# A convolution of 16 row tiles: from Toeplitz products over all earlier columns to blocks of 512 with a carried state

## The diff under test

The convolution of a group of 512 columns now takes only the input of its own 512 columns through a 128x512 Toeplitz table. What comes from earlier columns arrives through a state of 128 numbers (64 complex) at each border of 512 columns: `drive` products give what each block adds to the state, `hop` products with powers of the transition matrix carry it over one to six blocks, and one product with `readout` per group turns the state into 512 outputs. The setup has to make these matrices: ten squarings of a 128x128 f32 matrix, the transposed Cauchy terms, and nine doublings of the readout. Around it, the first normalisation and the scaling of x move from ScalarE to GpSimd; the second normalisation writes `act` directly, and its turn into columns is made by 32 TensorE transposes and 4 ScalarE copies instead of DMA transposes; the additions of GpSimd are gone (`BY_POOL` is empty), and VectorE adds all eight groups of every tile from the bank.

```diff
-CONVB = (0, 1, 5, 2, 3)
+OUTB = (0, 5, 1)
+STA, STB, TRB, INB = 2, 3, 4, 7
+BY_POOL = ()
--- TensorE, the loop over tiles
 for i in range(NI):
     for og in range(NOG):
-        first = 4 * og - (og % 2) * 4 if i in SHARED else 0
-        ...      # tdn / tup products of all earlier blocks, 4 of 512 columns per two groups
-        for J in range(first, 4 * og + 4):
-            e.matmul(bank[:, poff:poff + w], g.lnT[i % 2][:, J * 128:(J + 1) * 128], g.ttoep[:, roff:roff + w], ...)
-        if i in SHARED and og in (1, 3, 5):
-            ...      # the shared sums, 4 * a products of 512 columns
+        conv(i, og)
+        if og == 0:
+            hops(i)
+        if i >= 2:
+            in_scales(i - 2, i - 2, (og,))
+        if i >= 1 and 2 <= og <= 5:
+            turn_rows(i - 1, og - 2, TRB)
+        if i >= 1 and og == 6:
+            logits(i - 1, g.act[i - 1])
+    if i >= 1:
+        route_t(i - 1)
+    if i < 15:
+        drive(i + 1)
+def conv(i, og):
+    ...
+    for q in range(4):
+        J = 4 * og + q
+        mm = e.matmul(bank[:, 128 * q:512], g.lnT[i % 2][:, J * 128:(J + 1) * 128], g.ttoep[:, 0:512 - 128 * q], ...)
+    if og:
+        ...
+        mm = e.matmul(bank[:], g.state[(i + 1) % 2][:, 128 * (og - 1):128 * og], g.readout[:], start=False, stop=True)
+def drive(i):
+    for h in range(2):
+        e.wait_ge(g.s_tr[h], 16 * (i + 1))
+    ...      # 4 products of 512 columns, 4 of 384
+def hops(i):
+    e.wait_ge(g.s_ue, i + 1)
+    ...      # 9 products, 2688 columns in all
--- VectorE
 for i in range(NI):
     for og in range(NOG):
-        conv_epilogue(i, og)
-        s = og - (0 if i in SHARED else 3)
-        if 0 <= s <= 2 and 1 <= i < 15:
-            x_stats(i + 1, (0, 2, 5)[s], (2, 5, 8)[s])
+        conv_add(i, og)
+        conv_stats(i, og)
+        if later and og < 2:
+            x_stats(i + 1, (2, 5)[og], (5, 8)[og])
         ...
+        if i >= 2:
+            in_scale(i - 2, g.act[i - 2], og, INB)
+    if i < 14:
+        x_stats(i + 2, 0, 2)
--- GpSimd
-    ...      # tdn, tup, pair and the additions of the shared part
+def normalise_x(i, h):
+    ...
+    e.tensor_scalar(g.lnb[:, cols], g.xb[xbuf(i)][:, cols], g.col1[:, o + 3:o + 4], g.col1[:, o + 4:o + 5],
+                    ALU.mult, ALU.add).then_inc(g.s_n1, 1)
+def scale_x(i, h):
+    x = g.xb[xbuf(i)][:, h * 2048:(h + 1) * 2048]
+    e.tensor_scalar(x, x, g.col1[:, o + 6:o + 7], g.col1[:, o + 7:o + 8], ALU.mult, ALU.add).then_inc(g.s_xs, 1)
--- ScalarE
+    e.activation(g.act[i][:, cols], g.xb[xbuf(i)][:, cols], AF.Identity, ...)      # normalise_rows, 2 per tile
+    e.copy(g.act[i][:, b * 1024:(b + 1) * 1024], bfv(g, bank, 0, 1024))             # keep_columns, 4 per tile
--- SyncE
-            if i >= 1 and og == 1:
-                transpose_x(ln2_event(i - 1), g.act[i - 1])
-            if 1 <= i < 15 and og == (5 if i in SHARED else 6):
-                transpose_x(ln1_event(i + 1), g.lnT[(i + 1) % 2])
+            if 1 <= i < 15 and og in (5, 6):
+                transpose_x(i + 1, og - 5)
--- setup on TensorE
+def power(k):
+    e.matmul(bank[:, 0:128], fore, back, start=True, stop=True)
+    mm = e.matmul(bank[:, 128:256], back, fore, start=True, stop=True)
+    ...
+def turn(c):
+    ...      # 8 f32 products of 128 columns in each of 4 chunks
+def readback(side, turned, first):
+    for t in range(16):
+        mm = e.matmul(PB[2][:, 0:8], turned[:, 128 * t:128 * t + 128], g.weights[:, side + 8 * t:side + 8 * t + 8], ...)
+def read_power(k):
+    e.matmul(PB[4 + k % 2][:, 0:m], g.fb[k][:, 0:128], g.qf[:, 0:m], start=True, stop=True)
```

More of the change, by code:

```diff
@@ L49, in _host_consts @@
     E2 = np.exp(2j * np.pi * np.outer(i32, i32) / 32.0) / 4096.0
+    n64 = np.arange(64)
+    swap = np.zeros((128, 128))
+    swap[n64, 64 + n64], swap[64 + n64, n64] = -1.0, 1.0
+    fold = np.tile(np.eye(64), (2, 2)) / (2.0 * L)
+    squares = np.concatenate([np.eye(128), swap, fold, np.ones((128, 128))], axis=1)
+    c4 = cc.reshape(128, 2, 16)
+    weights = np.zeros((128, 2, 16, 2, 4))
+    for h in range(2):
+        weights[:, 0, :, h, 0], weights[:, 0, :, h, 1] = c4[:, h].real, c4[:, h].imag
+        weights[:, 1, :, h, 0], weights[:, 1, :, h, 1] = c4[:, h].imag, -c4[:, h].real
     def lanes(a):
@@ L65, in _host_consts, with setup_count, flat, pe_done @@
     }
+PE_SETUP = (
+    "vc_products sums rows outer first_column power kernel_sums turned power*2 kernel_sums turned "
+    "power*2 kernel_sums turned power*2 kernel_sums turned power*3 drive hops*2 fourier readout_sums "
+    "fourier folded p_sum read_power*7 flip read_power*2").split()
+ACT_SETUP = (
+    "step squares differences squares differences rows squares differences squares differences "
+    "first_column power turned power*2 turned power*2 turned power*2 turned power*3 drive hops*2 "
+    "taps toeplitz").split()
+DVE_SETUP = (
+    "zeros*2 products z_products*2 factors*2 input_column*2 first_power*2 reciprocal quotient_y "
+    "reciprocal quotient_y reciprocal quotient_y reciprocal quotient_y products*2 weights*4 "
+    "twiddled*2 halves*2 h_p*2 readout_column*2 read_power*9 readout").split()
+def setup_count(order, name, n):
+    seen = 0
+    for k, entry in enumerate(flat(order)):
+        seen += entry == name
+        if seen == n and entry == name:
+            return k + 1
+def flat(order):
+    return [w.split("*")[0] for w in order for _ in range(int(w.split("*")[1]) if "*" in w else 1)]
+def pe_done(name, n):
+    return setup_count(PE_SETUP, name, n)
+def act_done(name, n):
+    return setup_count(ACT_SETUP, name, n)
+def dve_done(name, n):
+    return setup_count(DVE_SETUP, name, n)
 class Space:
@@ L134, in declare @@
     g.lnT = [at("lnT0", R + 16384, [128, D], BF16), at("lnT1", R + 40960, [128, D], BF16)]
-    g.ttoep = at("ttoep", R + 49152, [128, D], BF16)
+    g.ttoep = at("ttoep", R + 49152, [128, 512], BF16)
+    g.readout = at("readout", R + 50176, [128, 512], BF16)
+    g.state = [at("state0", R + 51200, [128, 896], BF16), at("state1", Q, [128, 896], BF16)]
+    g.drive = at("drive", R + 53248, [128, 512], BF16)
+    g.hop = at("hop", R + 54272, [128, 768], BF16)
+    g.group = at("group", R + 55808, [128, 768], BF16)
     g.lnb = at("lnb", R + 57344, [128, D], BF16)
@@ L290, in declare, with by_pool, pool_adds, vector_adds @@
     return g
[L293 to L301, removed]
-            if i in SHARED and og in (1, 3, 5):
[L303 to L316, removed]
+BY_POOL = ()
+STATS = tuple((og,) for og in range(NOG))
+def by_pool(i, og):
+    return i < 14 and og in BY_POOL
+def pool_adds(i, og):
+    return sum(by_pool(j, o) for j in range(i + 1) for o in range(NOG) if j < i or o <= og)
+def vector_adds(i, og):
+    return 8 * i + og + 1 - pool_adds(i, og)
+def conv_bank(i, og):
+    return OUTB[(8 * i + og) % 3]
 def bfv(g, bank, lo, n):
@@ L559, in sync_prog, with transpose_x @@
     load_x(2)
-    e.wait_ge(g.k_zero, 1)
+    e.wait_ge(g.k_dve, dve_done("zeros", 1))
     e.dma_start(out=bass.AP(g.kpad, 0, [[127, 1], [1, 127]]), in_=g.zrow[0:1, 0:127]).then_inc(g.k_pad, 16)
[L563 to L571, removed]
+    def transpose_x(i, h):
+        e.wait_ge(g.s_n1, 2 * i + h + 1)
+        to, rows = rows_to_columns(g, g.lnT[i % 2], h)
+        e.dma_start_transpose(out=to, in_=rows).then_inc(g.s_tr[h], 16)
@@ L779, in pool_prog @@
+    normalise_x(0, 0)
+    normalise_x(0, 1)
+    scale_x(0, 0)
+    scale_x(0, 1)
+    normalise_x(1, 0)
+    normalise_x(1, 1)
+    for i in range(14):
+        add_part(i, 1)
+        add_part(i, 2)
+        if i:
+            normalise_x(i + 1, 0)
+            normalise_x(i + 1, 1)
+        add_part(i, 4)
+        scale_x(i + 1, 0)
+        add_part(i, 5)
+        scale_x(i + 1, 1)
+    normalise_x(15, 0)
+    normalise_x(15, 1)
+    scale_x(15, 0)
+    scale_x(15, 1)
     for m in range(128):
@@ L929, in act_prog, with squares @@
     e.wait_ge(g.s_a, n_a.up())
[L930 to L933, removed]
+    e.mul(g.step2[:, 2:3], g.step2[:, 1:2], 2.0).then_inc(g.k_act, 1)
+    e.wait_ge(g.k_act, act_done("step", 1))
+    e.wait_ge(g.k_dve, dve_done("zeros", 2))
+    def squares(c):
         cols = slice(c * FQ, (c + 1) * FQ)
@@ L987, in part_copy @@
+    def part_copy(i, og):
+        if not by_pool(i, og):
+            return
+        n = pool_adds(i, og)
+        e.wait_ge(g.s_cv, 8 * i + og + 1)
         if n > 2:
-            e.wait_ge(g.s_pa, 2 * (n - 2))
-        e.copy(g.part[n % 2][:], PB[conv_bank(i, "sum", a)][:]).then_inc(g.s_pc, 1)
+            e.wait_ge(g.s_pa, n - 2)
+        e.copy(g.part[n % 2][:], PB[conv_bank(i, og)][:]).then_inc(g.s_pc, 1)
     def route_exp(kk):
@@ L1022, in act_prog @@
-    ln2(14)
+    keep_power(0)
+    keep_turned(0)
+    keep_power(1)
+    keep_power(2)
+    keep_turned(1)
+    keep_power(3)
+    keep_power(4)
+    keep_turned(2)
+    keep_power(5)
+    keep_power(6)
+    keep_turned(3)
+    keep_power(7)
+    ln1(0)
+    keep_power(8)
+    keep_power(9)
```

(110 more changed lines are left out.)

678 lines of the change are left out of this document (405 added, 273 removed).

## The computation

```python
x = x + s4(layernorm(x))        # the stage that the change touches
x = x + ffn(layernorm(x))       # sign weights, per-row routed channel scales
x = x + attn(layernorm(x))
x = x + ffn(layernorm(x))

def s4(u, Lambda, p, q, Vc, Ct, Bp, D, log_step):     # u: rows x 4096
    B = Vc @ Bp                                       # 64 complex states
    at_roots = c * (k00 - k01 * (1.0 / (1.0 + k11)) * k10)   # Cauchy sums over the 64 states
    K = ifft(at_roots, L).real                        # 4096 taps
    y = irfft(rfft(u, n=2 * L) * rfft(K, n=2 * L), n=2 * L)[..., :L]   # causal convolution along a row
    return y + D[0] * u
```

## Baseline

| | us |
|---|---|
| timed, median of 2 runs | 4047.49 |
| timed, lowest and highest | 3923.07, 4171.91 |
| profiled execution, its own time | 3834.1 |
| profiled execution, span of its slowest core | 3832.5 |
| spans of the 8 cores | 3792.8 to 3832.5 |
| granted TensorE clock of the cores | 0.991 to 0.995 of full speed |

### Its profile

How to read it: one execution, slowest core, us unless ns; L and a number is a source line. 1 busy time by engine, 2 the same in 40 slices (tenths; PEclk the granted TensorE clock), 3 DMA queues, 4 the chain that set the end, 5 groups by cost and what they waited for, 6 DMA issues and landing times.

```text
span 3832.5 us, 60764 instructions; the slowest of 8 cores (3792.8 to 3832.5 us)
## 1 busy us (share of the span) xinstructions
PE 3702.4 (97%) x21464; PEld 1889.5 (49%) x21464; DVE 1734.8 (45%) x2830; ACT 804.9 (21%) x1100; POOL 719.3 (19%) x887
## 2 busy tenths in 40 slices
PE   6999999999999998999999999999989999999998
PEld 3444444444444444444444444444444444468887
DVE  4777743343444444653422222232355344455555
ACT  4555544333111104100000000000033111111111
POOL 3333102212001000000000005543501010111110
PEclk9999999999999999999999999999999999999999
DMA  5999979888455448896644456886774554445552
GB/s 154 218 230 212 220 160 194 184 185 207 149 164 164 147 138 225 205 207 122 114 75 74 76 100 156 189 206 163 177 222 148 172 146 150 146 142 177 183 177 92
DMA packets 383431, 629.70 MB, mean 164 GB/s; under 512 B 163650, under 2 KB 165122, under 8 KB 381090
## 3 DMA queue, kind: packets, MB, share of 16 engines
q1 hardware_dynamic: 285074, 347.71, 30.7%
q0 software_dynamic: 63760, 211.01, 28.3%
q10 hardware_dynamic: 34304, 67.12, 5.7%
HBM read 551.44 MB, written 167.78 MB: 188 GB/s over the span
## 4 chain that ended last, share of the span: by engine, by line
PE 83%; DMA 7%; DVE 5%; issue 2%; ACT 1%; POOL 1%; SPq 0%; DVEq 0%; ACTq 0%; POOLq 0%
PE PB L1880 32%; PE PB L1954 20%; PE PB L2079 11%; PE PB L2175 9%; PE PB L1840 3%; DMA lnT<-lnb 3%; PE PB L2098 3%; DMA rq<-r_scr 2%; DMA rch<-r_scr 2%; PE PB L1894 1%; PE PB L1833 1%; PE PB L1786 1%; DVE st L1313 1%; PE PB L1853 1%; POOL wtmp L836 1%
## 5 line engine op out<-in xcount | busy, mean ns | idle before, releaser
L1880 PE MATMUL PB<-sgn,act 128*128 128x512 fp8e4 x4096 | 914.9, 380 | 1.9 <-DVE act L1406 1.0
L1954 PE MATMUL PB<-act,wa 128*128 128x512 bf16 x3584 | 783.4, 380 | 1.1 <-DVE rch L1447 1.1
L1880 PEld LDWEIGHTS PB<-sgn,act 128*128 128x128 bf16 x4096 | 390.2, 98 | 465.5 <-issue 16.7
L1954 PEld LDWEIGHTS PB<-act,wa 128*128 128x128 bf16 x3584 | 351.4, 98 | 425.4 <-issue 6.2
L1880 PE MATMUL PB<-half,act 128*128 128x512 fp8e4 x2048 | 453.7, 380 | 0.0
L2079 PE MATMUL PB<-ring,act 128*128 128x512 bf16 x2048 | 450.9, 380 | 0.1
L2079 PEld LDWEIGHTS PB<-ring,act 128*128 128x128 bf16 x2048 | 198.3, 98 | 234.6 <-issue 1.7
L1880 PEld LDWEIGHTS PB<-half,act 128*128 128x128 bf16 x2048 | 197.4, 98 | 234.5 <-issue 7.2
L1440 DVE TENSOR_TENSOR PB<-PB,osc 128x512 f32<-128x512 f32 x192 | 133.4, 695 | 359.1 <-PE PB L1880 359.1
L1840 PE MATMUL PB<-ttoep,lnT 128*128 128x512 bf16 (+3 forms) x1152 | 232.8, 352 | 27.4 <-DMA lnT<-lnb 24.4
L1030 ACT CAST osc<-PB 128x512 bf16<-128x512 f32 x186 | 97.0, 593 | 757.9 <-PE PB L1802 757.9
(11 more groups left out here) (182 smaller groups left out, 3356.8 us busy)
## 6 DMA issues: line engine op xcount, KB each, us to landing
rch<-r_scr SPq DMA_DIRECT2D x352, 256.0 KB, 4.7
r_scr<-rch SPq DMA_DIRECT2D x256, 256.0 KB, 4.4
wa<-wqkv_pk POOLq DMA_DIRECT2D x112, 512.0 KB, 6.5
xb<-x_in SPq DMA_DIRECT2D x16, 2048.0 KB, 11.6
r_scr<-xb SPq DMA_DIRECT2D x128, 256.0 KB, 3.1
ring<-wffn_pk POOLq DMA_DIRECT2D x64, 512.0 KB, 14.2
rh<-r_scr ACTq DMA_DIRECT2D x32, 1024.0 KB, 6.2
rq<-r_scr ACTq DMA_DIRECT2D x64, 512.0 KB, 5.8
```

Source lines behind the costliest of these rows:

```text
L1880: mm = e.matmul(PB[b][:], z[:, c * 128:(c + 1) * 128], w[:, cc * 512:(cc + 1) * 512], start=(c == 0), stop=(c == CH - 1))
L1954: mm = e.matmul(PB[a_order(h, hp) % 6][:], g.wa[a_slot(n)][:, cc * 128:(cc + 1) * 128], mov, start=(c == 0), stop=(c == CH - 1))
```

## Expected

The prediction took the tile-to-tile chain, not TensorE, as the limit: first group at 90 to 95 us, tile 0 at 12, 15 tiles at 26, stage end near 495. Some 35 us off 3923 gave 3890 us, range 3770 to 4060.

## On the chip

Change in run time: +1.8%.

| | before | after |
|---|---|---|
| timed, median of all runs of both kernels | 3885.68 us (10 runs) | 3911.43 us (11 runs) |
| ratio of the runs, 95% interval | | 1.0182, 1.0137 to 1.0227 |
| profiled execution, span of its slowest core | 3832.5 us | 3891.3 us |
| spans of the 8 cores | 3792.8 to 3832.5 us | 3872.5 to 3891.3 us |

The kernel became slower by 1.8%. The medians also hold runs in which the cores of one or both dies had a lower granted clock and took longer, and every ratio in this document leaves such runs out: without them the runs of the table average 3830.4 us before and 3900.1 us after, a loss of 70 us.

The account below looks back on a forecast made before the run.

Parts of the forecast that it names:

- a gain of about 35 us: Whole kernel: the stage of the change ends near 495 us instead of about 530, some 35 us or about 1% gained.
- TensorE is nearly always busy, but not alone; taking products away doesn't by itself shorten a tile.: Tile loop before: besides TensorE, a chain of about 29 us a tile matches the stage's pace, so fewer products alone don't help.
- The chain of 29 us: Tile loop before: VectorE's first addition at 146.56 us, through the next tile's statistics and normalisation, to its transposes, ending 175.47 us.
- 24 to 29 us a tile, most likely 26.: Changed tile loop: time per tile from the new chain to the next tile, against about 29 us before.
- the prediction's chain: Changed tile: 12 VectorE operations (8.2 us), a fold, ScalarE 1.7 us, two GpSimd halves, transposes, then drive and first group 2.6 us.
- GpSimd's half at 2.1 to 3.9 us.: Normalisation in the changed tile: GpSimd's time for a half of 2048 with one tensor, estimated from 1.27 us for 512 columns.
- The transposes should land sooner, as half of them are gone.: Changed tile's DMA transposes: they land in less than the 12.56 us of before; no new figure given.
- Tile 0 at 12 us.: Start of the changed tile loop: tile 0 takes 12 us, ahead of 15 tiles at 26 us.
- The first group at 90 to 95 us.: Setup: squarings, turned Cauchy terms and readout doublings, in short waits between engines, delay the first group from 54.7 us.
- The strongest other side: Tile loop: normalisation at its upper bound, transposes behind the load of x; 30 us a tile, setup not won back, kernel 3960 us.
- The number.: Whole kernel: 3890 us, the gain put on the lower timed run of 3923 us; within 2% had chance 0.60.

## Afterwards

### Why the prediction was wrong

It forecast a gain of about 35 us; the kernel lost 1.8%, about 70 us. The main cause of the outcome is the setup: it puts off the first group from 55.2 to 103.2 us. With the state-space part of the setup left out (its matrices filled with zeros, so the output is incomplete), the first group started 41.2 us and the FFN 42.1 us sooner: the delay is passed on one for one to the FFN. The second cause is the join with the FFN, 22.2 us instead of 3.9. With the setup shortened so and the output scales copied ahead of the weight signs, the kernel took 1.0049 of the time before instead of 1.0182. Against these costs stood no gain, because the tiles take 457.8 us instead of 460.4, where the prediction had counted on some 70 us less.

- **"TensorE is nearly always busy, but not alone; taking products away doesn't by itself shorten a tile."** Right, and the heart of it. TensorE's busy time between 150 and 450 us fell from 279.8 to 189.7 us, the tiles by 2.6 us in all. The chain of 29 us read for it ends where the transposes land; from 205.3 to 230.9 us the chain of waits of the kernel before is TensorE's products alone, so the two chains took turns.
- **"24 to 29 us a tile, most likely 26."** This is the step that failed most: a tile took 30.6 us on the mean. In one of 31.85 us, first addition to first addition, the terms of the prediction's chain can be read. VectorE's operations up to the statistics took 7.8 us (forecast 8.2 and a fold), ScalarE's part with its waits 2.0 us (1.7), GpSimd's two halves 4.1 us (4.2 to 7.8), drive and first group 4.3 us at a granted clock of 0.50 (2.6). What is left, from the second half normalised at 198.3 us to the transposes landed at 212.1, took 13.8 us. The prediction gave this term no number; its total leaves some 7 to 8 us for it. It let the transposes begin as soon as the halves were ready. The first half is ready at 196.3 us, but SyncE has its transpose behind a store and issues it at 200.42, and the issue holds the queue for 6.08 us, as a 2 MB load is under way: with the transposes two groups earlier the first one's issue took 6.51 us right behind the load, and 1.75 us when it was put ahead of the load. Neither order made the tiles short. With the transposes earlier they took 444.1 us, and with the load behind them 450.3 us, as the statistics of the tile after next then wait for the load. So the wait is shown, but no run shows a tile without it.
- **"GpSimd's half at 2.1 to 3.9 us."** It took 2.05 us, just under the lower end. The Trainium skill, "GPSIMD Engine Reference", section 3.1, has a body of 1.03 cycles an element for one or two operations on one input and 2.6 for two inputs, at 1.2 GHz; worked out from it, an estimate for 2048 elements is 1.8 us and a fixed part. The trace agrees, with 2.05 us.
- **"The transposes should land sooner, as half of them are gone."** Right for the transfer, wrong in effect. The second transpose landed 4.6 us after its issue, where the wait for the transposes before was 12.56 us, and the DMA share fell from 0.95 to 0.62 between 150 and 450 us. But with the first one's issue ahead of it the pair took 11.4 us from the first issue to landing.
- **"Tile 0 at 12 us."** It took 15.4 us on the slowest core, from the addition at 105.47 us to tile 1's first at 120.88.
- **"The first group at 90 to 95 us."** Right in kind, 8 to 13 us too small. Small copies and their waits were counted, the f32 products are not in the prediction's list as a time: the 32 that turn the Cauchy terms took 20.5 us of TensorE.
- **The join** was missing from the sum: the prediction let the stage's end be the FFN's start. It took 22.2 us instead of 3.9, as the weights' loads are issued 8.5 us ahead of the last group instead of 21.7, and ScalarE has the last tile's normalisation and six weight signs ahead of the output scales that TensorE waits for. With the scales ahead of the signs it took 12.9 us.
- **The strongest other side** (30 us a tile, the transposes behind the load, the setup not won back) named what happened, but with GpSimd at its upper bound as a condition, which wasn't needed; its pace of 30 us is near what the tiles took.
- **The number.** That the forecast of 3890 us lies close to the 3900.1 us measured is luck. It was a gain taken off a timed run of 3923 us, while the kernel before averages 3830.4 us.

The other explanations carry little of it. With four of eight additions moved from VectorE to GpSimd the tiles took 449.5 us and the kernel 1.020 of the time before, so VectorE's additions are a small part at most. The clock is not settled. With TensorE fed until its clock stood at 0.95 instead of 0.78, the eight products of a drive took 1.63 us instead of 2.94, but the kernel took 1.019, as the fed products stood in the way; by these durations the drives of the 15 tiles could give back some 20 us (an estimate), and no run shows it. A loss behind the stage is not seen: with setup, scales and transposes all edited, the FFN started at 515.3 us against 519.5 before, the ratio was 0.9996, and cores whose clock stayed at 0.98 or more between 1100 and 1600 us took 3291 to 3306 us from there to the end, against 3286 to 3303 before.

### What to carry to other kernels

Before an algorithm with fewer operations is credited with time, write down the chain from one tile to the next with the place of each transfer in its issuer's order; here TensorE was 93% busy, a second chain was just as long, and removing a third of TensorE's busy time bought 2.6 of 460 us. Price the setup of the new form as serial time on every core, with f32 products counted: here it was paid in full up to the next stage, while a saving counts only where it ends last. And look at the next stage's start: work that was hidden behind a long stage (loads, sign conversions, copies in a fixed order) comes out when the stage's last part shrinks.

### What the runs showed of the hardware

- The issue of a DMA transpose on SyncE's queue is not short, and everything later in that queue waits. Right behind a 2 MB load the first of two took 6.0 to 8.5 us; issued ahead of the load it took 1.6 to 3.2 us. In the changed kernel, issued 6.4 us after the load, it took 6.08 us.
- TensorE's granted clock in the tiles was 0.78 with TensorE busy 64% of the time, and 0.95 with 85%. In the last 24 us of the setup it was 0.50, the lower level of 1.2 GHz.
- The recorded clock can be wrong ahead of its first change. On the slowest core it says 1.00 in the setup until 60 us, but two f32 products took 0.85 us from start to start, as on a core with a recorded 0.50 (0.86 us); on core 0 they took 0.44 us once its clock was back at 1.00. The Trainium skill, "TensorE: Matmul & The Clock Gate", Part 1, says that the array's default state is the throttled one and activity releases it. The trace agrees with the first half: on all 8 cores these products began at the slow pace, between 31.9 and 33.7 us. The second fits the tiles, where more products raised the clock, but the slowest core still had the slow pace at 56.7 us, with TensorE busy 9.3 of 10 us since 30 us.
- GpSimd's scale-and-shift of 128x2048 f32 took 2.05 us, no longer than ScalarE's 2.09 us for the same, while its addition of two 128x512 f32 tensors took 1.27 us in the kernel before.
- The drive's eight products took 2.94 us at the lower level and 1.63 us at the full clock.
